# A spiking feed-forward count: a five-step recurrence replaced by five comparisons of the input

## The edit

The count of spikes never falls when y rises, so it equals the number of five levels that y exceeds. The levels are found when the program is built, by bisection over float32 with the recurrence in float32 (reset from the membrane before the step, as in the reference). On VectorE one comparison writes `count` and four compare-and-add operations follow: 5 operations per group for 13. `charge` and `mem` go; `result` takes the residual sum and the normed output, and `raw_late` keeps the seventh staging slot for weights. For groups 0 to 2 the input is still `y_sb`, copied by ScalarE; for the last group the copy is left out and the five operations read the bank Y2 itself. They stand at n = 30 (first) and 31 to 34, and `residual_spikes` stays at n = 35.

```diff
@@ -39,8 +39,7 @@
 FT = FF // P
 VU = H * HD // D
 STEPS = 8
-SPIKE_STEPS, BETA = 5, 0.9
-LATER_STEPS = SPIKE_STEPS - 1
+SPIKE_STEPS, BETA, THRESHOLD = 5, 0.9, 1.0
 EPS = 1e-5
 NEG = 1e9
 LARGEST = float(np.finfo(np.float32).max)
@@ -55,6 +54,34 @@
 PIECE_ORDER = ["qk0", "v0", "qk1", "qk2", "lw0", "v1", "qk3", "qk4", "lw1", "v2", "qk5", "qk6", "lw2", "v3", "qk7",
                "lw3"] + [f"fc{i}" for i in range(4)] + [f"pj{i}" for i in range(4)]
 PIECES_FIRST = 3
+
+
+def spikes(y):
+
+    y, beta, threshold = np.float32(y), np.float32(BETA), np.float32(THRESHOLD)
+    mem, fired = np.float32(0), 0
+    for _ in range(SPIKE_STEPS):
+        reset = np.float32(mem > threshold)
+        mem = beta * mem + y - reset * threshold
+        fired += bool(mem > threshold)
+    return fired
+
+
+def spike_levels():
+
+
+    levels = []
+    for fired in range(1, SPIKE_STEPS + 1):
+        low, high = np.float32(0), np.float32(2 * THRESHOLD)
+        assert spikes(low) < fired <= spikes(high)
+        while np.nextafter(low, high) < high:
+            middle = np.float32((np.float64(low) + np.float64(high)) / 2)
+            low, high = (middle, high) if spikes(middle) < fired else (low, middle)
+        levels.append(float(low))
+    return levels
+
+
+LEVELS = spike_levels()
 
 
 def past(value):
@@ -141,7 +168,8 @@
         x2T_hi, x2T_lo = sb("x2T_hi", [DC, T], F32R), sb("x2T_lo", [DC, T], F32R)
         h_sb = sb("h_sb", [2, T])
         h_hi, h_lo = sb("h_hi", [2, T], F32R), sb("h_lo", [2, T], F32R)
-        y_sb, charge, mem, count = (sb(n, [G, D]) for n in ("y_sb", "charge", "mem", "count"))
+        y_sb, count, result = (sb(n, [G, D]) for n in ("y_sb", "count", "result"))
+        raw_late = sb("raw_late", [G, D])
 
 
         bn, mv = sb("bn", [3, G, 6]), sb("mv", [3, G, 2])
@@ -171,7 +199,7 @@
         x2t_mm, x2t_hi, x2t_evac = sem("x2t_mm"), sem("x2t_hi"), sem("x2t_evac")
         h_mm, h_relu, h_square, h_part, h_ready = (sem("h_" + n) for n in ("mm", "relu", "square", "part", "ready"))
         y_mm, y_evac, out_ready = sem("y_mm"), sem("y_evac"), sem("out_ready")
-        charged, reset, counted = sem("charged"), sem("reset"), sem("counted")
+        counted = sem("counted")
         added, ln_step, var_ready, log_taken, guess_ready = (
             [sem(f"ln{i}_{n}") for i in range(3)] for n in ("added", "step", "var", "log", "guess"))
         LN_OPS = 2 + 3
@@ -197,7 +225,7 @@
         PARTS = [parts(name) for name in PIECE_ORDER]
         EARLY = [pT[:, i] for i in range(4)] + [flat(p_sb[:, i]) for i in range(2)]
         EARLY += [o2T.rearrange("p b j q -> p (b j q)"), flat(x1T[:])]
-        LATER = [flat(t) for t in (y_sb[:], charge[:], mem[:], count[:], h_sb[:], x2[:, 0], x2[:, 1])]
+        LATER = [flat(t) for t in (y_sb[:], raw_late[:], result[:], count[:], h_sb[:], x2[:, 0], x2[:, 1])]
         RAW = EARLY + LATER
         N_ATTN = PIECE_ORDER.index("fc0")
 
@@ -285,7 +313,7 @@
 
             def result_out(g):
                 sp.wait_ge(out_ready, g + 1)
-                sp.dma_start(out[g], mem[:, :, :]).then_inc(out_stored, 16)
+                sp.dma_start(out[g], result[:, :, :]).then_inc(out_stored, 16)
 
             for g in range(GROUPS):
                 if g + 1 < GROUPS:
@@ -669,6 +697,8 @@
                 act.copy(h_hi[:, k % 2, :], h_sb[:, k % 2, :]).then_inc(h_part, 1)
 
             def y_copy(g):
+                if g == GROUPS - 1:
+                    return
                 act.wait_ge(y_mm, FT * (g + 1))
                 act.wait_ge(counted, SPIKE_STEPS * g)
                 act.copy(y_sb[:, :, :], Y2[:, :].rearrange("p (b d) -> p b d", b=G)).then_inc(y_evac, 1)
@@ -759,7 +789,7 @@
                 norm(1, g, x2[:, g % 2], x2[:, g % 2]).then_inc(x2_ready, 1)
 
             def norm_result(g):
-                norm(2, g, mem, mem).then_inc(out_ready, 1)
+                norm(2, g, result, result).then_inc(out_ready, 1)
 
 
             def maxima_self(i):
@@ -859,38 +889,27 @@
 
 
 
-            def spike_first(g):
-                dve.wait_ge(y_evac, g + 1)
-                dve.tensor_scalar(count[:, :, :], y_sb[:, :, :], 1.0, None, ALU.is_gt).then_inc(counted, 1)
-
-            def spike_charge(g, r):
-                before = y_sb if r == 1 else mem
-                if r == 1:
-                    dve.wait_ge(y_evac, g + 1)
-                dve.wait_ge(reset, LATER_STEPS * g + r - 1)
-                dve.scalar_tensor_tensor(charge[:, :, :], before[:, :, :], BETA, y_sb[:, :, :], ALU.mult, ALU.add)\
-                   .then_inc(charged, 1)
-
-            def spike_reset(g, r):
-                before = y_sb if r == 1 else mem
-                dve.wait_ge(charged, LATER_STEPS * g + r)
-                if r == 1:
-                    dve.wait_ge(out_stored, 16 * g)
-                dve.scalar_tensor_tensor(mem[:, :, :], before[:, :, :], 1.0, charge[:, :, :], ALU.is_gt, ALU.subtract,
-                                         reverse1=True).then_inc(reset, 1)
-
-            def spike_count(g, r):
-                dve.wait_ge(reset, LATER_STEPS * g + r)
-                dve.wait_ge(counted, SPIKE_STEPS * g + r)
-                dve.scalar_tensor_tensor(count[:, :, :], mem[:, :, :], 1.0, count[:, :, :], ALU.is_gt, ALU.add)\
+            def spike_level(g, i):
+                last_group = g == GROUPS - 1
+                y = Y2.rearrange("p (b d) -> p b d", b=G) if last_group else y_sb
+                if i == 0:
+                    if last_group:
+                        dve.wait_ge(y_mm, FT * (g + 1))
+                    else:
+                        dve.wait_ge(y_evac, g + 1)
+                    dve.tensor_scalar(count[:, :, :], y[:, :, :], LEVELS[i], None, ALU.is_gt).then_inc(counted, 1)
+                    return
+                dve.wait_ge(counted, SPIKE_STEPS * g + i)
+                dve.scalar_tensor_tensor(count[:, :, :], y[:, :, :], LEVELS[i], count[:, :, :], ALU.is_gt, ALU.add)\
                    .then_inc(counted, 1)
 
             def residual_spikes(g):
                 dve.wait_ge(counted, SPIKE_STEPS * (g + 1))
-                dve.scalar_tensor_tensor(mem[:, :, :], count[:, :, :], 1.0 / SPIKE_STEPS, x2[:, g % 2], ALU.mult,
+                dve.wait_ge(out_stored, 16 * g)
+                dve.scalar_tensor_tensor(result[:, :, :], count[:, :, :], 1.0 / SPIKE_STEPS, x2[:, g % 2], ALU.mult,
                                          ALU.add).then_inc(added[2], 1)
                 dve.wait_ge(added[2], g + 1)
-                norm_moments(2, g, mem)
+                norm_moments(2, g, result)
 
             x_rest_first()
             for i in range(PIECES_FIRST):
@@ -903,11 +922,11 @@
                 turn(time_bias, n, 8, STEPS)
                 turn(residual_x, n, 20, STEPS)
                 turn(residual_spikes, n, 35, STEPS)
-                turn(spike_count, n, 31, STEPS, 1)
+                turn(spike_level, n, 31, STEPS, 1)
                 turn(x2_rest, n, 21, STEPS)
-                turn(spike_count, n, 32, STEPS, 2)
-                turn(spike_count, n, 33, STEPS, 3)
-                turn(spike_count, n, 34, STEPS, 4)
+                turn(spike_level, n, 32, STEPS, 2)
+                turn(spike_level, n, 33, STEPS, 3)
+                turn(spike_level, n, 34, STEPS, 4)
                 pieces_turn(weight_lo, n, 1, 0)
                 turn(sums_self, n, 1)
                 turn(sums_x, n, 11)
@@ -916,20 +935,12 @@
                 turn(maxima_x, n, 10)
                 pieces_turn(weight_lo, n, 1, 1)
                 turn(norm_self, n, 9, STEPS)
-                turn(spike_charge, n, 30, STEPS, 1)
                 turn(norm_x, n, 20, STEPS)
-                turn(spike_charge, n, 31, STEPS, 2)
-                turn(spike_first, n, 30, STEPS)
+                turn(spike_level, n, 30, STEPS, 0)
                 turn(v_copy, n, 0, 2)
                 turn(keys_rest, n, 9, STEPS)
-                turn(spike_charge, n, 32, STEPS, 3)
-                turn(spike_charge, n, 33, STEPS, 4)
-                turn(spike_reset, n, 30, STEPS, 1)
                 turn(square, n, 21)
                 turn(maxima_self, n, 0)
-                turn(spike_reset, n, 31, STEPS, 2)
-                turn(spike_reset, n, 32, STEPS, 3)
-                turn(spike_reset, n, 33, STEPS, 4)
 
 
         @block.gpsimd
```

## What the kernel has to compute

```python
h = jnp.square(jax.nn.relu(jnp.einsum('bsd,fd->bsf', x, W_fc)))
y = jnp.einsum('bsf,df->bsd', h, W_proj)
def step(mem, _):                       # BETA 0.9, THRESHOLD 1.0
    reset = spike_fn(mem - THRESHOLD)   # 1.0 where positive, else 0.0
    mem_new = BETA * mem + y - reset * THRESHOLD
    spk = spike_fn(mem_new - THRESHOLD)
    return (mem_new, spk)
_, spks = jax.lax.scan(step, jnp.zeros_like(y), None, length=5)
ffn = jnp.sum(spks, axis=0) / 5
x = _layernorm(x + ffn)
```

## Where the time went without the edit

| | before |
|---|---|
| median of the runs | 327.41 us |
| the profiled execution | 327.0 us |
| its slowest core, span | 324.5 us |
| granted TensorE clock of that core, mean | 0.968 |
| TensorE busy | 282.8 us (87%) |
| VectorE busy | 201.2 us (62%), 665 instructions |
| ScalarE busy | 211.7 us (65%) |
| GpSimd busy | 93.3 us (29%) |

### Profiler output for the unedited kernel

One profiled execution on the slowest core, in us unless ns is written; L12 is line 12 of the kernel. 1 busy time (PEld: TensorE's weight loads), 2 busy tenths in 40 slices (PEclk: granted clock), 3 DMA queues, 4 the chain that ended last, 5 costly groups with the idle time before them and its releaser, 6 DMA issues.

```text
span 324.5 us, 6947 instructions; the slowest of 8 cores (318.5 to 324.5 us)
## 1 busy us (share of the span) xinstructions
PE 282.8 (87%) x2360; PEld 240.9 (74%) x2360; DVE 201.2 (62%) x665; ACT 211.7 (65%) x810; POOL 93.3 (29%) x113
## 2 busy tenths in 40 slices
PE   8699989788999999999999999999889898857500
PEld 8598978577887867888897888897767766746400
DVE  2346566564354654644437347358879699959776
ACT  3468786387798777869866776697667787332300
POOL 1032151013135203114432322243504355323300
PEclk9899999799999999999999999999999999999965
DMA  6998530300000020000001000000000000000000
GB/s 110 226 204 282 210 96 20 98 2 0 2 2 13 8 97 2 1 2 2 1 19 65 2 2 1 0 3 2 1 2 12 23 0 3 32 0 3 32 0 32
DMA packets 8962, 13.10 MB, mean 40 GB/s; under 512 B 1888, under 2 KB 3424, under 8 KB 8928
## 3 DMA queue, kind: packets, MB, share of 16 engines
q1 hardware_dynamic: 8928, 12.67, 14.2%
HBM read 11.61 MB, written 1.05 MB: 39 GB/s over the span
## 4 chain that ended last, share of the span: by engine, by line
PE 62%; DVE 20%; issue 7%; ACT 4%; DMA 3%; POOL 2%; SPq 1%; POOLq 0%; DVEq 0%; ACTq 0%
PE bank_qk L310 15%; PE bank_y L315 10%; PE bank_scores L374 6%; PE bank_hc L384 5%; PE bank_scores L315 4%; PE bank_hc L310 4%; DVE p_sb L832 3%; PE bank_y L310 3%; PE bank_pt L468 3%; PE bank_qk L444 3%; DVE charge L871 3%; DMA pT<-in_weights 3%; DVE mem L879 2%; DVE bn L729 1%; PE bank_pv L485 1%
## 5 line engine op out<-in xcount | busy, mean ns | idle before, releaser
L640 ACT ACTIVATE p_sb<-p_sb,negmax 128x128 f32<-128x128 f32 x128 | 49.6, 391 | 8.7 <-DVE negmax L832 8.7
L979 POOL TENSOR_TENSOR h_lo<-h_sb,h_hi 128x256 fp32r<-128x256 f32 x32 | 25.4, 795 | 102.9 <-ACT h_hi L669 102.9
L948 POOL TENSOR_TENSOR vn<-v_sb,rsum 128x256 f32<-128x256 f32 x32 | 22.7, 710 | 107.7 <-DVE rsum L773 103.2
L590 ACT ACTIVATE e_sb<-bank_scores,negmax 128x128 f32<-128x128 f32 x128 | 45.5, 373 | 3.2 <-DVE negmax L767 3.1
L832 DVE CUSTOM_DVE_ANT_0 p_sb<-bank_scores,tbias 128x128 f32<-128x128 f32 x128 | 29.4, 285 | 24.5 <-PE bank_scores L315 20.5
L972 POOL TENSOR_TENSOR p_sb<-p_sb,rsum 128x512 f32<-128x512 f32 x32 | 34.3, 1072 | 3.4 <-DVE rsum L840 2.3
L767 DVE TENSOR_REDUCE negmax<-bank_scores 128x4 f32<-128x512 f32 x32 | 22.0, 688 | 12.0 <-PE bank_scores L374 11.7
L374 PE MATMUL bank_scores<-q_sb,k_sb 64*128 64x128 f32 x256 | 23.1, 299 | 5.4 <-ACT k_sb L581 3.6
L315 PE MATMUL bank_y<-wpj_hi,h_lo 128*128 128x256 f32 x64 | 21.0, 327 | 7.4 <-POOL h_lo L979 7.4
L590 ACT ACTIVATION_READ_ACCUMULATOR e_sb<-bank_scores,negmax 128x1 f32 x128 | 26.9, 210 | 0.0
L310 PE MATMUL bank_qk<-x_hi,wqk_lo 128*128 128x256 f32 x112 | 25.0, 304 | 1.6 <-DVE q_lo L822 1.0
(11 more groups left out here) (168 smaller groups left out, 802.7 us busy)
## 6 DMA issues: line engine op xcount, KB each, us to landing
pT<-in_weights SPq DMA_DIRECT2D x5, 256.0 KB, 6.8
x_raw<-in_xT SPq DMA_DIRECT2D x4, 256.0 KB, 4.6
c_raw<-in_cT SPq DMA_DIRECT2D x4, 256.0 KB, 3.0
x<-in_weights SPq DMA_DIRECT2D x4, 256.0 KB, 5.5
x_res<-in_x SPq DMA_DIRECT2D x4, 256.0 KB, 2.8
out<-mem SPq DMA_DIRECT2D x4, 256.0 KB, 2.0
y_sb<-in_weights SPq DMA_DIRECT2D x3, 256.0 KB, 7.2
vb_sb<-in_v_b SPq DMA_DIRECT2D x4, 128.0 KB, 9.4
```

The costliest lines, as they stand in the source:

```text
L590: last = act.activation(e_sb[:, i % 2, hh, b, :], SS[:, hh, b * P:(b + 1) * P], ACT.Exp, bias=negmax1[:, i % 2, n:n + 1], accum_out=sums1[ ...
L640: last = act.activation(p_sb[:, j % 2, h, :], p_sb[:, j % 2, h, :], ACT.Exp, scale=-1.0, bias=negmax2[:, j % 2, h:h + 1], accum_out=sums2[ ...
L948: pool.tensor_tensor(vn[:, i % 2, :, :].rearrange("p b (h d) -> p b h d", h=2), v_sb[:, i // 2 % 2, :, i % 2 * P:(i % 2 + 1) * P].rearrang ...
L979: pool.tensor_tensor(h_lo[:, k % 2, :], h_sb[:, k % 2, :], h_hi[:, k % 2, :].bitcast(F32), ALU.subtract)\
```

## Expected

VectorE alone was taken to bound the tail, its queue the last group's feed-forward, and TensorE mostly groups 0 and 1. Gains 5.6 + 2.5 + 1.3 = 9.4 us took 327.4 to 318.0 us, range 314.5 to 321.0.

## Measured

The edit saved 4.0% of the run time.

The changed kernel takes 314.85 us (median of 4 runs, 313.83 to 315.03). The kernel before took 327.69 us (median of 4 runs) beside it. The ratio is 0.9603 with a 95% interval of 0.9568 to 0.9638: faster by 12.8 us, where 9.4 were forecast. The time lies inside the stated range, 0.35 us above its lower end (314.5).

A forecast was written before the change was run, and what follows sets the result against it.

The forecast's parts named there:

- squares and norms that come forward everywhere: Across the kernel: the case in which these operations start earlier in all stages, giving 314.5 us, the range's lower end.
- The tail after the last product: Last product to residual: VectorE alone sets the time; 9.2 us becomes five operations of 0.72, 3.6 us, gaining 5.6 us.
- The last group's feed-forward, while group 2 is counted: Recurrence operations delay squares the next product waits for; 1.5 us for the first delay, 1.0 for later ones: 2.5 us.
- Groups 0 and 1: Counted while all stages overlap: 11 us of VectorE goes, but TensorE is busy 28.1 of 30 us; 1.3 us returns.
- The way to the other side: TensorE's products: a denser stream lowers mean granted clock from 0.968 to 0.92, adding some 14 us, about 332 us total.

## Afterwards

### Why the prediction was right, and where a step missed

The kernel went from 327.69 to 314.85 us. The main cause is that eight serial VectorE operations are gone behind the last product, where nothing runs beside them: 5.55 us with the copy that is left out. Another 6.9 us came back while groups 0 to 2 were counted. The forecast was 318.0 us in a range of 314.5 to 321.0, and the time lies 0.35 us inside its lower end; that it lies inside at all owes something to luck, since that end stood for squares and norms that come forward everywhere, with no term worked out for it.

The gains below are read between instructions that every trace has: the first stretch runs from the start of group 1's feed-forward to that of group 2's (group 0 is counted in it), the second on to that of group 3's, which is the last, the third from there to the last product, and the fourth to the last residual sum.

**The tail after the last product.** The prediction held that VectorE alone sets the time from the last product to the last residual, that 9.2 us would become five operations of 0.72, 3.6 us, and that all of it would come back: 5.6 us. It became 3.66 us, a gain of 5.55, on every core. With the five comparisons in the last group alone the kernel took 322.0 us for 327.36, and no other stretch moved. This is the largest single cause of the gain. With the last group's comparisons made on a ScalarE copy and not in the bank the tail was 4.02 us: the bank is worth 0.36 us, the eight operations that are gone 5.19.

**The last group's feed-forward, while group 2 is counted.** Forecast: 2.5 us, because the recurrence's operations stand ahead of the squares that the next product waits for. Measured: 22.06 to 18.83 us, 3.2 us. The reading was right that the work of VectorE sets the beat there: ScalarE waited 8.7 us for squares in this stretch before and 3.8 after. The size was 0.7 short. Eight unused operations put into the queue's old places brought 2.9 us of it back. The same eight put behind the squares brought back 3.37, for there each pair stood ahead of the next step's square, which started 1.6 us behind its ReLU.

**Groups 0 and 1.** This is the step that failed. The prediction took 1.3 us for both, by one argument: TensorE is busy 28.1 of 30 us there, so little can return. The gain was 1.12 us for group 0 and 2.58 for group 1, 3.7 us in all. The row of 28.1 of 30 us is from 210 to 240 us and bears on group 0 alone. Group 1 is counted where no self-attention is left, from 256 to 287 us, and TensorE is busy only 26.50 of 31.06 us there while VectorE is busy 26.88. One busy share was used for two stages with different loads.

The mechanism in group 1's stretch was not in the prediction at all: it runs through GpSimd. TensorE waited 2.12 us there for the normed weights that GpSimd makes, and 0.21 us after the change. Operations of the recurrence's form hold up GpSimd's and are held up by them. Eight unused operations with both operands in SBUF brought back 2.09 us of that stretch; the same eight, at the same places, with one operand from a bank, brought back 0.14 us, although VectorE was busy 3.1 us more than without them. With both operands in SBUF single operations of 0.68 us took up to 1.47 and GpSimd's of 0.73 took 1.27; with an operand from a bank none took more than 0.692. What this shows is the price of operations of the recurrence's form. That the recurrence itself paid it is read from its trace, where the charges (0.9 of the membrane plus the input), 0.68 us alone, took up to 1.37, and from the 2.09 of 2.58 us that the stand-ins returned. It did not pay it in the same instructions: the four splits of the hidden tile that GpSimd makes beside the stand-ins took 1.18 to 1.28 us for 0.73, while beside the recurrence only two were long (1.05 and 1.18), and of TensorE's three waits there one stands behind a product of GpSimd's that took 1.49 us for 1.04, and two go back to a GpSimd that had waited 0.7 us for VectorE, whose queue held a count of 1.16 us for 0.68. How the 2.58 us divide between the collisions and the queue for the recurrence itself is not shown.

In the last group's feed-forward the bank operand brought the cost from 2.91 to 1.65 us, so at least 1.26 us are the same effect there; how the rest divides was not settled. For group 0 this was not tried.

The Trainium skill, "SBUF — State Buffer", section "Who interferes with whom", states that "A DVE instruction with two SBUF inputs contends with a GpSimd instruction that reads SBUF", and that with at most one SBUF input, outside the two-port modes, it doesn't. These runs agree: 1.47 us against 0.692 at most for the same shape.

**The clock.** The way to the other side was a lower granted clock under the denser stream. It did not come: the slowest core shows a mean of 0.975 after, 0.968 before, and the first three stretches run at 1.00 on it.

The sum of the forecast was 9.4 us; the stretches gained 5.55 + 3.23 + 3.70 = 12.48 us. Of the 3.1 us that were missing, 2.4 are the term for groups 0 and 1.

### What to carry to other kernels

Price a removed VectorE operation stage by stage: after the last product it was worth its whole time (5.19 us for 8, 0.65 each), in a stage where TensorE is busy 95% it was worth 0.14 us (1.12 for 8), and in one at 85% it was worth 0.32 (2.58 for 8). These are means over eight: of unused operations put back, the first four cost a fifth of what eight did in the stage at 85% (0.44 of 2.09 us). Where GpSimd works beside VectorE, look at the spread of the durations first: an operation with two SBUF operands that takes 0.68 us at the median and 1.4 at most may have a partner it collides with, so look at what GpSimd runs beside it. With one operand in a bank the same work was nearly free while the cross-attention still ran (0.14 us for 2.09), and cost 1.65 us for 2.91 in the last group's feed-forward. When operations are taken away from a tail, count the instructions, not the copy: skipping a copy of 0.59 us gave 0.36, because the first comparison was 0.27 dearer on the bank.

The Trainium skill, "VectorE: DVE Perf Modes", section "Rules for kernel authors", puts the choice for elementwise work on a product as accepting the plain rate on the bank or copying first "if you'll do many ops". Here only the first of five comparisons gained by the copy (0.43 for 0.70 us); the other four took 0.72 each on either.

### What the runs showed of the hardware that was not expected

In the changed kernel four of the eight cores have a third stretch (from the start of the last group's feed-forward to the last product) of 20.06 to 20.14 us and four of 18.82 to 18.83. The extra 1.24 us and more is TensorE's clock. Busy time of each engine around the start of the last group's feed-forward, on core 5 (with the extra time):

```profile
283.00:284.00 1.00, 1.00 (x4) 1.00 (x5) 0.00 (x0) 0.00 (x0) 0.32 (x1) 0.50 0.00 0
284.00:285.00 1.00, 1.00 (x6) 1.00 (x6) 0.00 (x0) 0.33 (x1) 0.00 (x0) 0.50 0.00 0
```

and on core 6 (without it):

```profile
285.00:286.00 1.00, 1.00 (x11) 1.00 (x9) 0.12 (x1) 0.39 (x1) 0.00 (x0) 1.00 0.00 0
```

The windows are 1 us long and count from each core's start. On core 5 the granted clock falls to 0.50 (1.2 GHz) as the products start after the wait for group 3's norm and transposes, and rises again within some 3 us; on core 6, behind the same wait of 1.40 us for `x2T_lo`, it stays at 1.00 (2.4 GHz). In the kernel before one core of eight shows this step (23.32 us for 22.07). The program is the same on all cores, so the rows do not say what decides it. The slowest core of the profiled execution had no such step in that stretch either before or after, and so it does not enter the gains given above.
